# Two graph-attention layers and a normalised sparse sum: destination rows held as 8-bit numbers and loaded 12 blocks ahead

**Profiler page.** The page is one execution under the profiler, slowest core; times in us unless marked ns, Lnnn a source line. Parts: engine busy times, 40 slices in busy tenths (PEclk is TensorE's granted clock), DMA queues, the critical chain, the costliest instruction groups (busy, mean ns, idle before and its releaser), DMA issues. The chain is left out here.

```text
span 3233.9 us, 73716 instructions
## 1 busy us (share of the span) xinstructions
PE 2282.0 (71%) x16370; PEld 1911.0 (59%) x16370; DVE 2665.3 (82%) x13178; ACT 1274.3 (39%) x5090; POOL 2091.8 (65%) x2385
## 2 busy tenths in 40 slices
PE   2699999999976999999998635455550555555552
PEld 1488888888864888888887512222220555554542
DVE  6399999999983988998997769999991587877877
ACT  0344444444423444444454203333330244454545
POOL 1888777777408888887883017777775777766600
PEclk9999999999997999999999855555555787686875
DMA  1688877878636888887886234444422778787763
GB/s 37 181 237 235 234 232 232 235 226 239 193 106 181 234 235 230 245 240 224 238 242 176 75 116 160 160 152 147 149 97 67 200 197 234 203 225 214 198 172 111
DMA packets 601935, 607.14 MB, mean 188 GB/s; under 512 B 115570, under 2 KB 544804, under 8 KB 595354
## 3 DMA queue, kind: packets, MB, share of 16 engines
q1 hardware_dynamic: 548826, 523.48, 54.2%
q0 software_dynamic: 52672, 78.97, 9.7%
HBM read 419.48 MB, written 182.65 MB: 186 GB/s over the span
## 5 line engine op out<-in xcount | busy, mean ns | idle before, releaser
L1967 PE MATMUL r_p<-r_xg,r_A 128*128 128x128 f32 x2352 | 394.6, 338 | 362.1 <-DVE r_A L1839 362.1
L1967 PEld LDWEIGHTS r_p<-r_xg,r_A 128*128 128x128 f32 x2352 | 363.8, 245 | 393.1 <-DVE r_A L1839 393.0
L1284 POOL DMA_INDIRECT q_hs<-h,q_idx x392 | 426.7, 1089 | 201.4 <-DMA q_idx<-in_src_dram 135.6
L1796 POOL DMA_INDIRECT r_xa<-xtab,r_idx x392 | 435.8, 1112 | 181.6 <-issue 120.3
L1560 PE MATMUL q_pX<-q_hb,q_onehot 128*96 128x128 f32 x3128 | 483.6, 277 | 78.3 <-DVE q_prod L1343 75.9
L598 POOL DMA_INDIRECT src_sorted<-src_recs,p_pos x392 | 400.5, 1022 | 202.6 <-issue 105.5
L1394 DVE TENSOR_SCALAR q_A<-iota_n,q_place,q_acol 96x128 f32<-96x128 f32 x1564 | 522.5, 384 | 0.0
L1284 POOL DMA_INDIRECT q_hs<-in_x_dram,q_idx x392 | 408.2, 1041 | 161.8 <-DMA q_idx<-in_src_dram 96.7
L1581 PE MATMUL q_pO<-q_m,q_A 97*128 97x128 f32 (+1 forms) x3128 | 481.4, 276 | 0.0
L1467 ACT COPY q_mt<-q_pM 128x128 f32<-128x128 f32 (+1 forms) x784 | 207.8, 265 | 687.4 <-PE q_pM L1548 682.4
L1575 PE MATMUL q_pO<-q_w,q_hT 128*128 128x256 f32 x1564 | 473.1, 384 | 2.5 <-DVE q_pre L1401 1.3
(11 more groups left out here) (273 smaller groups left out, 4771.3 us busy)
## 6 DMA issues: line engine op xcount, KB each, us to landing
q_m<-g SPq DMA_DIRECT2D x782, 96.0 KB
h<-q_o SPq DMA_DIRECT2D x194, 256.0 KB
q_eg<-in_edge_attr_dram SPq DMA_DIRECT2D x96, 512.0 KB, 4.0
g<-q_mt SPq DMA_DIRECT2D x96, 512.0 KB
r_xg<-xs SPq DMA_DIRECT2D x196, 198.0 KB
q_rows<-rows SPq DMA_DIRECT2D x196, 192.0 KB
xtab<-p_a SPq DMA_DIRECT2D x12, 2112.0 KB
xs<-r_xa SPq DMA_DIRECT2D x48, 528.0 KB
```

What stands on the lines that cost most here:

```text
L1284: pool.indirect_dma_start(out=hs[0:p, r, c, :], out_offset=None, in_=hin, in_offset=bass.IndirectOffsetOnAxis(ap=idx[0:p, r, c:c + 1], axi ...
L1796: pool.indirect_dma_start(out=xa[0:p, r, c, :], out_offset=None, in_=xtab, in_offset=bass.IndirectOffsetOnAxis(ap=idx[0:p, r, c:c + 1], ax ...
L1967: last = nc.tensor.matmul(pR[k][:, h * P:(h + 1) * P], A[:, k, j, h * P:(h + 1) * P], xg[:, k, j, 0:P], start=(j == 0), stop=(j == SJ - 1))
```

**Starting point.**

| | before |
|---|---|
| median of three runs | 3236.15 us |
| the profiled execution | 3235.66 us, span 3233.9 us |
| busy in the span: TensorE, VectorE, GpSimd, ScalarE | 2282.0, 2665.3, 2091.8, 1274.3 us |
| mean granted TensorE clock | 0.82 of full speed |
| data moved | 607.14 MB, mean 188 GB/s |

**Task.**

```python
def _layer(h, efeat, src, dst, W1, b1, W2, b2, W3, b3):
    m = (h[src] + efeat) @ W1 + b1
    score = jnp.sum(h[dst] * m, axis=-1)
    smax = jax.ops.segment_max(score, dst, num_segments=N_NODES)
    smax = jnp.where(jnp.isfinite(smax), smax, 0.0)
    w = jnp.exp(score - smax[dst])
    denom = jax.ops.segment_sum(w, dst, num_segments=N_NODES)
    wsum = jax.ops.segment_sum(w[:, None] * m, dst, num_segments=N_NODES)
    neigh = wsum / jnp.maximum(denom, 1e-30)[:, None]
    deg = jax.ops.segment_sum(jnp.ones_like(score), dst, num_segments=N_NODES)
    self_msg = jnp.where((deg == 0)[:, None], h @ W3 + b3, h @ W2 + b2)
    x = self_msg + neigh
    return jnp.where(x >= 0, x, x * NEG_SLOPE)
...
x = _layernorm(x + _layer(_layer(x, ...), ...))
# messages edge_weight * artanh-scaled x[dst], summed by src, tanh-scaled, added, normalised
x = _layernorm(x + _L1_gnn_ref(x, edge_weight, src, dst))
```

**Change tried.** The table of destination rows is stored as unsigned 8-bit numbers in place of bf16: rows outside 0 to 254 are set to 255 first, with three VectorE instructions in the first stage in place of one. In the layers the rows' tile becomes a ring of 16 blocks in place of 8 (the same bytes per partition), with four semaphores in place of two, and its loads are issued 12 blocks ahead of the block in hand in place of 8. The node features' loads are also issued 12 blocks ahead in place of 8, in their ring of 16 as before. The one-hot table stays f32 and its ring stays at 8 blocks.

```diff
-        "g": dram("g", [E, P], F32), "rows16": dram("rows16", [RC * P, W], BF16), ...
+        "g": dram("g", [E, P], F32), "rows8": dram("rows8", [RC * P, W], U8), ...
...
-                    nc.vector.tensor_copy(rel16[:, :, :], rel[:, :, :]).then_inc(s_rel, 1)
+                    link(nc.vector.tensor_scalar(inside[:, :, :], rel[:, :, :], 0.0, 255.0, ALU.is_lt, ALU.mult))
+                    link(nc.vector.tensor_tensor(inside[:, :, :], inside[:, :, :], rel[:, :, :], ALU.max))
+                    nc.vector.tensor_scalar(rel8[:, :, :], inside[:, :, :], 255.0, None, ALU.min).then_inc(s_rel, 1)
...
+    RB = 16
...
-        rows = sb("rows", [P, 2, HG, W], BF16)
+        rows = sb("rows", [P, RB // HG, HG, W], U8)
...
-        s_st, s_rows = groups("st"), groups("rows")
+        s_st = groups("st")
+        s_rows = [sem(f"rows{k}") for k in range(RB // HG)]
...
                 def load_rows(first):
-                    b = first.slot % UN // HG
-                    if first.exists(UN):
-                        wait_apart(sp, s_E, first.count(HG - UN))
-                    sp.dma_start(rows[:, b, :, :], d["rows16"][bass.ds(first.number, HG), :]...
+                    b = first.slot % RB // HG
+                    if first.exists(RB):
+                        wait_apart(sp, s_E, first.count(HG - RB))
+                    sp.dma_start(rows[:, b, :, :], d["rows8"][bass.ds(first.number, HG), :]...
...
-                    for step, ahead, size in (..., (load_rows, 8, HG), (nodes, 8, HG), (load_same, -4, GB)):
+                    for step, ahead, size in (..., (load_rows, 12, HG), (nodes, 12, HG), (load_same, -4, GB)):
...
                 def encode(n):
+                    z = n.slot % RB // HG
-                        dve.wait_ge(s_rows[b], n.dma_count(slots=UN))
+                        dve.wait_ge(s_rows[z], n.dma_count(slots=RB))
...
-                    V.tensor_scalar(onehot[:, b, k, :], rows[:, b, k, :], lane[:, 0:1], None, ALU.is_equal, ALU.add,
+                    V.tensor_scalar(onehot[:, b, k, :], rows[:, z, k, :], lane[:, 0:1], None, ALU.is_equal, ALU.add,
                                     accum_out=cnt[:, n.slot:n.slot + 1]).then_inc(s_E, 1)
```

More of the change, by code:

```diff
@@ L4 @@
 from concourse import mybir
-F32, F16, BF16, I32 = mybir.dt.float32, mybir.dt.float16, mybir.dt.bfloat16, mybir.dt.int32
+F32, F16, BF16, I32, U8 = mybir.dt.float32, mybir.dt.float16, mybir.dt.bfloat16, mybir.dt.int32, mybir.dt.uint8
 ALU = mybir.AluOpType
@@ L120, in build @@
         "xtab": dram("xtab", [N, XW], F32), "xs": dram("xs", [E, XW], F32), "sup": dram("sup", [SB * SN, P], F32),
-        "g": dram("g", [E, P], F32), "rows16": dram("rows16", [RC * P, W], BF16), "same": dram("same", [RC * P, 2, W + 1], F32),
+        "g": dram("g", [E, P], F32), "rows8": dram("rows8", [RC * P, W], U8), "same": dram("same", [RC * P, 2, W + 1], F32),
     }
@@ L252, in counting_sort @@
             rel = sb("rel", [P, RC, W], F32)
-            rel16 = sb("rel16", [P, RC, W], BF16)
+            rel8 = sb("rel8", [P, RC, W], U8)
+            inside = sb("inside", [P, RC, W], F32)
             same = sb("same", [P, RC, 2, W + 1], F32)
@@ L309, in _ @@
                     sp.wait_ge(s_rel, 2)
-                    sp.dma_start(d["rows16"].rearrange("(c p) w -> p c w", p=P), rel16[:, :, :]).then_inc(s_wst, 16)
+                    sp.dma_start(d["rows8"].rearrange("(c p) w -> p c w", p=P), rel8[:, :, :]).then_inc(s_wst, 16)
                     sp.wait_ge(s_same, 1)
@@ L1212, in load_rows @@
                 def load_rows(first):
-                    b = first.slot % UN // HG
-                    if first.exists(UN):
-                        wait_apart(sp, s_E, first.count(HG - UN))
-                    sp.dma_start(rows[:, b, :, :], d["rows16"][bass.ds(first.number, HG), :].rearrange("(o b) w -> o b w", o=1)
+                    b = first.slot % RB // HG
+                    if first.exists(RB):
+                        wait_apart(sp, s_E, first.count(HG - RB))
+                    sp.dma_start(rows[:, b, :, :], d["rows8"][bass.ds(first.number, HG), :].rearrange("(o b) w -> o b w", o=1)
                                  .to_broadcast([P, HG, W])).then_inc(s_rows[b], 16)
@@ L1256, in body @@
                             begin(n + (AHEAD + k))
-                    for step, ahead, size in ((put, PUT, GT), (get, GET, GT), (load_rows, 8, HG), (nodes, 8, HG), (load_same, -4, GB)):
+                    for step, ahead, size in ((put, PUT, GT), (get, GET, GT), (load_rows, 12, HG), (nodes, 12, HG), (load_same, -4, GB)):
                         first = group_at(n, ahead, size)
@@ L1322, in encode_group @@
                     count = min(HG, NB - first.number)
-                    dve.wait_ge(s_rows[b], first.dma_count(slots=UN))
+                    z = first.slot % RB // HG
+                    dve.wait_ge(s_rows[z], first.dma_count(slots=RB))
                     if first.exists(UN):
                         dve.wait_ge(s_X, first.count(HG - UN))
-                    V.tensor_scalar(onehot[:, b, 0:count, :], rows[:, b, 0:count, :], lane[:, 0:1], None, ALU.is_equal).then_inc(s_E, count)
+                    V.tensor_scalar(onehot[:, b, 0:count, :], rows[:, z, 0:count, :], lane[:, 0:1], None, ALU.is_equal).then_inc(s_E, count)
                 def present(n):
```

**Estimate beforehand.** The prediction took TensorE to set the pace in both layers, with VectorE close behind. About 55 us of TensorE's waits off 3236 us gave 3181 us; it predicted 3182 us, range 3155 to 3225 us.

**Effect.** New time over old: 0.9934, so faster.

The kernel after takes 3211.51 us, the median of four runs (3205.76 to 3216.11), against 3235.16 us for the kernel before in the same comparison. The ratio is 0.9934, with a 95% interval of 0.9921 to 0.9947: 0.66% faster, or 0.0066 x 3235 = 21 us (the two medians are 23.65 us apart). One of the four runs of the kernel before was in a slower state, 3302.9 us, and is left out of the ratio. I had predicted 3182 us.

The account below looks back on a forecast made before the run.

Parts of the forecast that it names:

- TensorE sets the pace, VectorE is close behind: Both layers: TensorE at full clock busy 370 of 400 and 363 of 390 us, with VectorE close behind.
- The wait of VectorE for the destination rows is the load, its 'issue' part too, and twice the lead takes it away: Before the one-hot: 33.6 and 28.1 us by layer, plus 70.7 us under "issue"; eight blocks of time instead of four.
- So TensorE gets back most of its 75.9 us of waiting for the products, about 55 us: Both layers: TensorE's 75.9 us in 97 waits before own_rows bounds the gain; about 55 us comes off.
- a few long stalls: Some long stalls (9.9 us) come from a slow queue stretch that also delays the message windows; half of those stay.
- In the first layer VectorE is nearly full, so small waits stay: First layer: VectorE has little time to spare, so small waits stay; no size given.
- The first load of each layer moves ahead of a 512 KB load: Start of each layer: the first load of destination rows is issued before a 512 KB load; no time given.
- The first stage gets two more VectorE instructions, about 1 us each: First stage: two added VectorE instructions of 768 elements, about 1 us each.
- The 8-bit input leaves the grouped encoding at 620 ns: Layers' grouped encoding on VectorE stays 620 ns; at its maximum of 1096 ns, 47 us more VectorE time in a layer.
- The strongest way to slower: the node loads 12 ahead hold SyncE: Node loads wait for the block just transposed, delaying windows; 0.5 us per 196 groups, no gain: 3334 us; over 2% slower 0.03.
- the likeliest of my three cases: Whole kernel: a time within 2% of the kernel before, chance 0.64; faster by over 2% 0.33, slower 0.03.

**Why the prediction was wrong.**

The main cause of the outcome is that in the second layer SyncE, the engine that issues the loads and stores, is the limit, before and after the change. Its own instructions, with the gaps under 0.1 us between them, fill 627 of 640 us there in both kernels, 2.0 us for each block of nodes, and it waits for others for 3 to 4 us only. With two bounds-check instructions for each block taken out of its stream, and nothing else, the kernel before fell to 3182.97 us (ratio 0.985) and the kernel after to 3175.73 us (0.9823), where the change itself gave 0.9934. Below this is called SyncE relieved. By one profiled execution each it took 35.0 us off the second layer of the kernel after and 7.8 us off the first.

Some words of what follows: the products are VectorE's multiplication of a block's node features with its messages, for which TensorE has to wait; a window is the load of a block's messages, which VectorE needs for the products; the steady piece is 640 us from the middle of the second layer (1060 to 1700 us).

- **TensorE sets the pace, VectorE is close behind.** This was incomplete, and everything after it hung on it. TensorE was busy for 93% of the layers, but a third engine that does no arithmetic, and so is not in the profile's busy times, was at 97 to 98%. The plain sign was there: the queue of SyncE waited for 3.0 us in 640 us of the kernel before.
- **The wait of VectorE for the destination rows is the load, its 'issue' part too, and twice the lead takes it away.** Right. The lead went from 5.2 to 12.4 us, and in the steady piece a wait of 41.7 us went to nothing, with the longer lead alone too.
- **So TensorE gets back most of its 75.9 us of waiting for the products, about 55 us.** This is the step that failed. It got back 21.7 us, and the kernel 21 us. It put at nothing what VectorE would wait for next. In the steady piece VectorE's 41.7 us for the rows went, and its waits ahead of the products and for the stores of results grew from 6.3 to 46.0 us (27.7 us with no releaser in the trace, 9.1 us put down to TensorE, 9.2 us to a store). With the windows issued one block earlier both waits ahead of the products went, so they hung on the windows, and the wait for the stores became 54.9 us, at 3222.56 us. With SyncE relieved all three fell to 2.8 + 0.3 us. So the windows and the stores were late because the stream that issues them was. I had foreseen late windows only in a few long stalls. Of the 54.2 us that TensorE still waits, 18.3 us lie in the steady piece, 18.3 us in 640 us of the first layer, and 17.6 us elsewhere.
- **In the first layer VectorE is nearly full, so small waits stay.** Right: 18.3 us of short waits stay there, in the kernel after and with SyncE relieved alike, and VectorE is busy for 627 and 630 of 640 us. SyncE was as full there as in the second layer (623 of 640 us before, 625 after), and relieving it took only 7.8 us off this layer of the kernel after. That VectorE's own work is what holds it is likely and not shown. The first layer's gain from the change, 805.2 to 796.5 us, is the larger part of the gain that one profiled execution of each shows in the layers; the second gave 797.0 to 792.9 us.
- **The first load of each layer moves ahead of a 512 KB load.** It moved and brought little: the longest wait of VectorE for the first rows of the second layer went from 18.2 to 16.0 us.
- **The first stage gets two more VectorE instructions, about 1 us each.** Near enough: the three took 0.56, 0.96 and 0.56 us, where the one had taken 0.56 us.
- **The 8-bit input leaves the grouped encoding at 620 ns.** Right, it took 605 ns, and so did bf16 with the longer lead alone. The Trainium skill ("VectorE: DVE Perf Modes", "Mode 2×_2P — use both read ports for one tensor") asks for a single source, in SBUF, and an even outermost dimension for two results in each cycle. The trace agrees in so far as 768 elements took the same 605 ns from 8 bits as from 16.
- **The strongest way to slower: the node loads 12 ahead hold SyncE.** It did not come. With the node loads alone put back to 8 ahead the ratio was 0.9942 against 0.9934 for the whole change. In the trace of the kernel after SyncE never waits for a transpose.

The 3211.51 us do lie in my range of 3155 to 3225 us, and the likeliest of my three cases, within 2%, came. That is the width of the range and not the mechanism: I had forecast 54 us and got 21.

What the halves are worth stays open in part: the 8-bit numbers alone gave 0.9974 (0.996 to 0.9988), the longer lead alone 0.9987 (0.9967 to 1.0006), together 0.9934. With SyncE relieved in both kernels the change is worth about 7 us (3182.97 to 3175.73 us); the intervals of the two ratios (0.9829 to 0.987 and 0.9801 to 0.9844) overlap.

**What to carry to other kernels.**

Before a wait is counted as time to be had, look at the engine that issues the transfer: add up all the records of its queue, register loads and bounds checks too, since none of them counts as busy, and see whether it ever waits. If it hardly does, suspect that a longer lead passes most of the wait to the next transfer of the same stream, as it did in the second layer here, and try cutting an instruction of the stream; here two for each block were worth 1.5% of the kernel before, more than twice the whole change. A full queue is a sign and no proof: in the first layer of the kernel after SyncE was as full, and the same cut gave 7.8 us where it gave 35.0 us in the second; there VectorE was busy for 627 of 640 us as well, in the second for 585. The Trainium skill ("Perfetto Trace Analysis", "What "DMA-bound" means") tells an issuing engine that is the limit by a track that is solid with DMA slices; here the DMA issues were only 275 of 640 us, 43%, and the engine was full all the same.

**What the runs showed of the hardware.**

- Reading one value into a register of SyncE took 0.27 us in the median but 0.43 us in the mean, up to 1.28 us, and the bounds check behind it 0.15 + 0.02 us. With the gaps between them it was 223.8 us for 312 blocks (second layer, 1060 to 1700 us, kernel after), 0.72 us each, twice the 0.36 us of issuing a 96 KB window. Without the check it was 153.5 us for 325, 0.47 us each.
- Halving the broadcast rows (192 to 96 KB written for four blocks, in as many packets: 601,935 in both kernels) lowered the DMA share of the same 640 us from 0.83 to 0.79. It was 0.79 with the 8-bit numbers alone as well, and 0.83 with the longer lead alone.
